# A non-local block: theta of all blocks projected at once, six of them kept in DRAM

**Profiler page.** One profiled execution on the slowest core, in us unless ns is written; L12 is line 12 of the kernel. 1 busy time (PEld: TensorE's weight loads), 2 busy tenths in 40 slices (PEclk: granted clock), 3 DMA queues, 4 the chain that ended last, 5 costly groups with the idle time before them and its releaser, 6 DMA issues. The chain is left out here.

```text
span 2623.2 us, 40553 instructions
## 1 busy us (share of the span) xinstructions
PE 2386.1 (91%) x10378; PEld 1889.0 (72%) x10378; DVE 2132.6 (81%) x4165; ACT 1782.6 (68%) x2833; POOL 1273.4 (49%) x932
## 2 busy tenths in 40 slices
PE   8999999999999999999999999999999978666655
PEld 6777777878787878787878787878787765544443
DVE  7888888888888888888888888888888876755555
ACT  1767686868585867676767676776768686655554
POOL 4456555656555555555556565656555546000000
PEclk9999999999999999999999999999999989987787
DMA  3213131212122221212121212121313128899999
GB/s 119 93 45 101 45 102 41 92 53 80 55 75 69 68 74 53 84 60 85 60 76 49 93 52 89 52 93 44 101 44 101 41 68 266 299 405 400 399 401 371
DMA packets 167444, 321.13 MB, mean 122 GB/s; under 512 B 11744, under 2 KB 12384, under 8 KB 167264
## 3 DMA queue, kind: packets, MB, share of 16 engines
q1 hardware_dynamic: 114272, 218.79, 24.9%
q10 hardware_dynamic: 52992, 100.68, 10.1%
HBM read 218.76 MB, written 100.66 MB: 122 GB/s over the span
## 5 line engine op out<-in xcount | busy, mean ns | idle before, releaser
L1188 POOL TENSOR_TENSOR ring_lo<-scores,ring_hi 128x512 fp32r<-128x512 f32 x512 | 722.0, 1411 | 514.4 <-ACT ring_hi L654 496.8
L654 ACT ACTIVATE ring_hi<-scores 128x512 fp32r<-128x512 f32 x1016 | 611.4, 623 | 273.0 <-PE ty_ps L429 256.1
L920 DVE TENSOR_SCALAR_CACHE_REDUCE scores<-f_ps 128x512 f32<-128x512 f32 x1024 | 682.5, 683 | 114.2 <-POOL ring_lo L1188 85.7
L927 DVE TENSOR_TENSOR ring_lo<-scores,ring_hi 128x512 fp32r<-128x512 f32 x512 | 535.8, 1047 | 97.5 <-ACT ring_hi L654 94.6
L636 ACT ACTIVATE scores<-scores,neg_max 128x2048 f32<-128x2048 f32 x256 | 511.1, 1997 | 12.4 <-ACT y L685 8.7
L427 PE MATMUL ty_ps<-ring_hi,gn_lo 128*128 128x512 f32 x1024 | 419.6, 410 | 23.9 <-DVE gn_lo L971 13.6
L427 PE MATMUL f_ps<-th_hi,phi_lo 128*128 128x512 f32 x992 | 403.6, 407 | 27.1 <-DVE scores L920 24.1
L428 PE MATMUL ty_ps<-ring_lo,gn_hi 128*128 128x512 f32 x1024 | 403.5, 394 | 0.0
L429 PE MATMUL ty_ps<-ring_hi,gn_hi 128*128 128x512 f32 x1024 | 403.3, 394 | 0.0
L1176 POOL TENSOR_TENSOR xm_lo<-x_raw,xm_hi 128x512 fp32r<-128x512 f32 x192 | 253.4, 1320 | 299.8 <-ACT xm_hi L664 299.8
L429 PE MATMUL f_ps<-th_hi,phi_hi 128*128 128x512 f32 x992 | 389.8, 393 | 0.0
(11 more groups left out here) (141 smaller groups left out, 3984.7 us busy)
## 6 DMA issues: line engine op xcount, KB each, us to landing
x_raw<-x_dram SPq DMA_DIRECT2D x194, 512.0 KB, 3.6
scores<-x_dram SPq DMA_DIRECT2D x126, 512.0 KB, 15.3
out_dram<-scores ACTq DMA_DIRECT2D x126, 512.0 KB, 8.5
y_dram<-y ACTq DMA_DIRECT2D x128, 256.0 KB, 2.0
scores<-y_dram SPq DMA_DIRECT2D x62, 512.0 KB, 15.8
x_raw<-x_dram SPq DMA_DIRECT2D x64, 256.0 KB, 3.1
out_dram<-x_raw ACTq DMA_DIRECT2D x2, 512.0 KB, 8.3
x_raw<-y_dram SPq DMA_DIRECT2D x1, 512.0 KB, 4.3
```

The lines of the kernel that those rows point to most:

```text
L654: nc.scalar.activation(ring_hi[:, slot(j), :], exp_tile(k, j), ACT.Identity).then_inc(p_hi_made, 1)
L920: nc.vector.tensor_scalar(exp_tile(k, j), f_ps[:, j % 4, :], 1.0, None, ALU.mult, ALU.max, accum_out=block_max[:, j, k:k + 1]).then_inc(f_ ...
L927: nc.vector.tensor_tensor(ring_lo[:, slot(j), :], exp_tile(k, j), f32(ring_hi[:, slot(j), :]), ALU.subtract).then_inc(p_lo_dve, 1)
L1188: nc.gpsimd.tensor_tensor(ring_lo[:, slot(j), :], exp_tile(k, j), f32(ring_hi[:, slot(j), :]), ALU.subtract).then_inc(p_lo_pool, 1)
```

**Timings so far.**

| | us |
|---|---|
| median of 3 runs | 2621.51 |
| the profiled execution's own time | 2625.36 |
| its span in the trace | 2623.2 |
| PE busy (matmuls) | 2386.1 (91%) |
| DVE busy | 2132.6 (81%) |
| ACT busy | 1782.6 (68%) |
| POOL busy | 1273.4 (49%) |
| one image, from its projections to those of the next | 136.67 |

**Reference program.**

```python
g_x = maxpool2(conv1x1(x, g_w, g_b)).reshape(b, inter, -1).transpose(0, 2, 1)
theta_x = conv1x1(x, theta_w, theta_b).reshape(b, inter, -1).transpose(0, 2, 1)
phi_x = maxpool2(conv1x1(x, phi_w, phi_b)).reshape(b, inter, -1)
f = jnp.einsum('bni,bis->bns', theta_x, phi_x)
f_div_C = jax.nn.softmax(f, axis=1)
y = jnp.einsum('bns,bsi->bni', f_div_C, g_x)
...
wy = conv1x1(y, W_w, W_b)
mean = wy.mean(axis=(0, 2, 3))
var = ((wy - mean[None, :, None, None]) ** 2).mean(axis=(0, 2, 3))
...
return wy + x
```

**Change tried.** Theta of all eight blocks is made in the projections, from the split of x that phi and g use. Of blocks 0 and 1 it is split at once and kept in SBUF. Of blocks 2 to 7 ScalarE writes it as float32 with its bias to one of two tiles `th32`, SyncE stores it to columns of `y_dram` and loads it back during the main stage, where ScalarE makes the high part and GpSimd the low part. The second load of x and its splits are gone. x has two buffers instead of three, and the blocks are taken in their natural order. Six instead of four low parts of the scaled g, and eight instead of six high parts ahead of the last block's phi, are made within the projections, and the sums of y and the Gram matrix are added up in the main stage of the next image.

```diff
-        x_raw = sb("x_raw", [P, 3, CH, NB])
-        xm_hi = sb("xm_hi", [P, NB], F32R)
-        xm_lo = sb("xm_lo", [P, NB], F32R)
-        th_hi = sb("th_hi", [P, NB], F32R)
-        th_lo = sb("th_lo", [P, NB], F32R)
+        x_raw = sb("x_raw", [P, 2, CH, NB])
+        th32 = sb("th32", [P, 2, NB])
+        th_hi = sb("th_hi", [P, 2, NB], F32R)
+        th_lo = sb("th_lo", [P, 2, NB], F32R)
...
-        LOADS = K + K - 2
-        BUF = [(i + 1) % 3 if i < K else (i - K) % 3 for i in range(LOADS)]
+        LOADS = K
+        BUF = [i % 2 for i in range(LOADS)]
...
+            def store_th(b, k):
+
+                sp.wait_ge(th_staged, kept(b, k) + 1)
+                sp.dma_start(th_cols(b, k), th32[:, k % 2, :]).then_inc(th_out[k % 2], 16)
+
+            def load_th(b, k):
+
+                if k < 4:
+                    wait_th_stored(sp, b, K - 2 + k % 2)
+                else:
+                    sp.wait_ge(th_lo_pool, kept(b, k - 2) + 1)
+                sp.dma_start(th32[:, k % 2, :], th_cols(b, k)).then_inc(th_in[k % 2], 16)
+
+            def loads(b, following):
+
+                for i in range(2, K):
+                    load(b, i)
+                    if i >= 5:
+                        store_th(b, i - 3)
+                for k in range(K - 3, K):
+                    store_th(b, k)
+                if following is not None:
+                    load(following, 0)
+                    load(following, 1)
+                for k in range(2, K):
+                    load_th(b, k)
...
-            def theta_early(b, k):
-
-                wait(pe, th_lo_made, blk(b, k))
-                x_hi, x_lo = proj_x(ORDER[k])
+            def theta(b, k):
+
+                if k in (1, 2):
+                    wait(pe, th_lo_made, 2 * b + k)
+                else:
+                    wait(pe, th_staged, kept(b, k) if k else b * KEPT)
+                x_hi, x_lo = proj_x(k)
                 split_product(t_ps, weights(0, x_hi, x_lo), True, True).then_inc(theta_mm, 1)
 
-            def theta_half(b, k, c):
-
-                wait(pe, xlo_theta, b * (2 * (K - 2)) + (2 * (k - 2) + c + 1))
-                if c == 0:
-                    wait(pe, th_lo_made, blk(b, k))
-                split_product(t_ps, [(w_hi[:, c, 0, :], w_lo[:, c, 0, :], xm_hi[:, :], xm_lo[:, :])],
-                              c == 0, c == CH - 1).then_inc(theta_mm if c == CH - 1 else theta_half_mm, 1)
...
@@ PE, projections
-                    if k in ORDER[:2]:
-                        theta_early(b, ORDER.index(k))
+                    theta(b, k)
                     if k:
                         transpose_g(b, k - 1)
...
@@ ACT
+            def stage_theta(b, k):
+
+                wait(act, theta_mm, blk(b, k) + 1)
+                if k < 4:
+                    wait(act, th_lo_pool, b * KEPT)
                 else:
-                    wait(act, theta_half_mm, b * (K - 2) + (k - 1))
-                nc.scalar.activation(xm_hi[:, :], x_raw[:, BUF[i], c, :], ACT.Identity).then_inc(xhi_theta, 1)
...
+                    wait_th_stored(act, b, k - 2)
+                nc.scalar.activation(th32[:, k % 2, :], t_ps, ACT.Identity, bias=bias[:, 0:1]).then_inc(th_staged, 1)
+
+            def kept_theta_hi(b, k):
+
+                wait(act, th_in[k % 2], b * (8 * KEPT) + 16 * ((k - 2) // 2 + 1))
+                wait(act, f_mm, tile(b, k - 1, 0))
+                nc.scalar.activation(theta_tile(k)[0], th32[:, k % 2, :], ACT.Identity).then_inc(th_hi_made, 1)
...
@@ ACT, projections
                     if e is not None and k == K - 1:
-                        for j in range(6):
+                        for j in range(J):
                             scaled_g_hi(e, 0, j)
...
@@ DVE, projections and main
-                    if e is not None and k == K - 1:
-                        scaled_g_lo(e, 0, 0)
-                        scaled_g_lo(e, 0, 1)
                     pool_g(b, k)
                     if k >= 1:
                         copy_gT(b, k - 1)
-                    if k == 0:
-                        theta_lo(b, 0)
...
+                    if k < 2:
+                        theta_lo(b, k)
...
+                    if e is not None and k == K - 1:
+                        for j in range(4):
+                            scaled_g_lo(e, 0, j)
...
-                    scaled_g_lo(e, 0, 2)
-                    scaled_g_lo(e, 0, 3)
+                    scaled_g_lo(e, 0, 4)
+                    scaled_g_lo(e, 0, 5)
...
@@ POOL
-            def theta_x_lo(b, k, c):
-                wait(pool, xhi_theta, b * (2 * (K - 2)) + (2 * (k - 2) + c + 1))
-                nc.gpsimd.tensor_tensor(xm_lo[:, :], x_raw[:, BUF[K + k - 2], c, :], f32(xm_hi[:, :]),
-                                        ALU.subtract).then_inc(xlo_theta, 1)
+            def kept_theta_lo(b, k):
+
+                wait(pool, th_hi_made, blk(b, k) + 1)
+                hi, lo = theta_tile(k)
+                nc.gpsimd.tensor_tensor(lo, th32[:, k % 2, :], f32(hi), ALU.subtract).then_inc(th_lo_pool, 1)
```

More of the change, by code:

```diff
@@ L41, in nonlocal_block_kernel @@
     HN = HK * NB
+    TURN = 2
+    KEPT = K - 2
     assert IC == P and C == 2 * P and J == K == 8 and N == K * NB
@@ L83, in nonlocal_block_kernel @@
         pivot = sb("pivot", [P, 2])
-        y_sum = sb("y_sum", [P, K])
+        y_sum = sb("y_sum", [P, 2, K])
         y_sums = sb("y_sums", [P, K])
@@ L125, in nonlocal_block_kernel @@
         y2 = [scores[:, 2 * CH:2 * CH + 2, n * NB:(n + 1) * NB] for n in range(NBUF)]
-        spare = [x_raw[:, u, :, :] for u in range(3)]
+        spare = [x_raw[:, u, :, :] for u in range(2)] + [th32[:, :, :]]
         spare += [gT[:, B % 2, :, :].rearrange("p (h a) i -> p h (a i)", h=2)]
@@ L154, in nonlocal_block_kernel @@
         w_split_lo = sem("w_split_lo")
-        x_in = [sem(f"x_in{i}") for i in range(3)]
+        x_in = [sem(f"x_in{i}") for i in range(2)]
+        th_staged = sem("th_staged")
+        th_out = [sem(f"th_out{i}") for i in range(2)]
+        th_in = [sem(f"th_in{i}") for i in range(2)]
         y_out = sem("y_out")
         xhi_proj = sem("xhi_proj")
-        xhi_theta = sem("xhi_theta")
         xlo_proj = sem("xlo_proj")
         xlo_proj_dve = sem("xlo_proj_dve")
-        xlo_theta = sem("xlo_theta")
-        theta_half_mm = sem("theta_half_mm")
         phi_mm = sem("phi_mm")
@@ L179, in nonlocal_block_kernel @@
         th_lo_made = sem("th_lo_made")
+        th_lo_pool = sem("th_lo_pool")
         f_stored = sem("f_stored")
@@ L236, in slot @@
             return j % 4
-        ORDER = (0, K - 1) + tuple(range(1, K - 1))
-        LOADS = K + K - 2
-        BUF = [(i + 1) % 3 if i < K else (i - K) % 3 for i in range(LOADS)]
+        LOADS = K
+        BUF = [i % 2 for i in range(LOADS)]
         def former_load(i):
@@ L264, in wait_x_lo, with kept, wait_th_stored, th_cols @@
         def wait_x_lo(eng, b, i):
[L266 to L271, removed]
+            eng.wait_ge(xlo_proj, blk(b, i) + 1)
+            if i in DVE_X:
+                eng.wait_ge(xlo_proj_dve, b * len(DVE_X) + (DVE_X.index(i) + 1))
+        def kept(b, k):
+            return b * KEPT + (k - 2)
+        def wait_th_stored(eng, b, k):
+            wait(eng, th_out[k % 2], b * (8 * KEPT) + 16 * ((k - 2) // 2 + 1))
+        def th_cols(b, k):
+            return y_dram[b, :, k * NB:(k + 1) * NB]
         PLACE = (0, 1, "G", 0, 1, "G", 0, 1)
@@ L286, in wait_proj_x_free @@
             if former:
-                wait(eng, g_mm, blk(b, former[-1] + 1))
-                if former[-1] == 0:
-                    wait(eng, theta_mm, blk(b, 0) + 1)
+                wait(eng, theta_mm, blk(b, former[-1]) + 1)
             elif not (isinstance(b, int) and b < 2):
                 wait(eng, y_mm, tile(b - 1, 0, 0) - (2 if PLACE[k] == 0 else 0))
-            elif isinstance(b, int) and b == 1 and PLACE[k] == 1:
-                wait(eng, f_mm, tile(1, 0, 0))
         def exp_tile(k, j):
@@ L303, in last_image, with theta_tile @@
             return isinstance(v, int) and v == B - 1
[L305 to L309, removed]
+        def theta_tile(k):
+            return th_hi[:, k % 2, :], th_lo[:, k % 2, :]
         def y_bank(v, k):
@@ L351, in load @@
             def load(b, i):
-                k = i if i < K else ORDER[i - K + 2]
-                cols = slice(k * NB, (k + 1) * NB)
+                cols = slice(i * NB, (i + 1) * NB)
                 former = former_load(i)
@@ L372, in _ @@
             sp.dma_start(chans[:, :, :], chan.rearrange("(c p) t -> p c t", p=P)).then_inc(W_arrived, 16)
[L373 to L377, removed]
+            loads(0, 1)
+            with sp.Fori(1, B - 1) as b:
+                loads(b, b + 1)
+            loads(B - 1, None)
             def load2(t, n, part):
@@ L393, in _ @@
             sp.wait_ge(y_out, 16 * ((1 + IMGS) * K))
-            sp.wait_ge(xlo_theta, B * (2 * (K - 2)))
+            sp.wait_ge(th_lo_pool, B * KEPT)
+            sp.wait_ge(xlo_proj, B * K)
```

(97 more changed lines are left out.)

14 lines of the change are left out of this document (3 added, 11 removed).

**Estimate beforehand.** TensorE was taken to bound the kernel, so its idle time decides: 2.2 us recovered less 1.4 lost is 0.8 us per image, 12 us over 15 images, plus some 6 us in the first: 2603 us, range 2572 to 2634.

**Effect.** New time over old: 0.9821, so faster.

The changed kernel takes 2574.49 us (median of 4 runs, 2573.31 to 2575.16), against 2621.66 us of the kernel before on the same chip: ratio 0.9821, 95% interval 0.9807 to 0.9835. It is 47.2 us faster.

What follows compares the result with a forecast made beforehand.

Steps and rivals of the forecast that it cites:

- No matmul goes, 8.2 us of theta move from stage to stage, idle time of TensorE decides: Projections and main stage: 36 theta matmuls per image change stage, 8.2 us less and 8.2 us more; only TensorE's idle time counts.
- VectorE no longer limits a projection block, 1.2 us per image: Projections: with 4.4 us of TensorE work per block against VectorE's 3.6, 6 x 0.2 = 1.2 us per image recovered.
- The first image brings 6 us, as its main stage has scores alone: First image, whose main stage has scores alone: some 6 us gained, besides 12 us over 15 images.
- VectorE's list at the start of the main stage gets shorter, 1 us per image: Start of main stage: VectorE loses two products and one theta split, some 1.5 us, 1 us counted as gain.
- The third load comes late, a loss of 1 us per image: Projections: with two x buffers block 2's copy comes some 2 us later; TensorE waits for theta 0's split, about 1 us lost.
- The fourth main block gets tight, a loss of 0.4 us: Fourth block of the main stage: VectorE gets tight, 0.4 us lost per image.
- The strongest way to slower: Late third load stalls TensorE 2 to 3 us, clock falls, 1.5 us more: 2 us per image, 2650 us; slower 0.23.

**Why the prediction was right in its direction and 2.5 times too small.**

Main cause: the change is two changes. One moves theta into the projections. The other moves the place where ScalarE and VectorE jump back to the start of their loop over the images (the turn of the loop) from ahead of the first main block, where TensorE waits for VectorE, to behind the second, where VectorE has time to spare. With the turns put back where they were, the changed kernel took 2601.47 us, 21.4 us less than before; the moved turns are worth the other 25.8 of the 47.2 us. The forecast, 2603 us, was 18.6 us of gain and did not count the turns at all.

That 18.6 us is close to the 21.4 us of theta alone is in part luck. The forecast had 0.8 us per image, as 1.2 in the projections, 1.0 at the start of the main stage, less 1.0 for a late load and 0.4 for the fourth main block. With the turns put back an image gained 1.17 us (136.62 to 135.45), but as 1.1 in the projections and 1.2 in the last seven main blocks, less 1.1 in the first: three of the four terms were off, and their errors largely cancelled.

Point by point:

- No matmul goes, 8.2 us of theta move from stage to stage, idle time of TensorE decides. Right: the projections grew by 6.84 us, which is 8.2 less recovered time, and TensorE issues 10378 matmuls in both.
- VectorE no longer limits a projection block, 1.2 us per image. Right, and 1.4 us came back, though not as six times 0.2: four of the block distances gave back 0.3 to 0.4 us each (from 3.22 to 4.24 us with 1.37 us more matmuls, for one), the others nothing.
- The first image brings 6 us, as its main stage has scores alone. Right: it went from 86.85 to 80.65 us.
- VectorE's list at the start of the main stage gets shorter, 1 us per image. This is the step that failed. The first block did get 1.77 us shorter, but with the turns put back it was 16.33 us long, 1.1 us longer than before, though VectorE's list was the shorter one. In the prediction TensorE's idle time at that place was read as too much work for VectorE. Most of it was a gap of 1.0 to 1.3 us in which VectorE stood for nothing that the profile shows, at the turn of its loop, in images 3 to 14 and not in 1, 2 and 15. With the turns moved in the kernel before, and nothing else, the block took 13.99 us, and in the changed kernel 13.42 us: of the 1.77 us the move alone gives 1.20, and at most 0.6 are left for the shorter list. The new place of the turn is in the code of the change, as main(b + 1, b, range(TURN), b - 1), and the prediction put it at nothing.
- The third load comes late, a loss of 1 us per image. This failed too. The load is late (VectorE waits 1.98 us for it in image 7) and TensorE waits 0.69 us for the split of theta 0 behind it. But in the kernel before TensorE waited 0.69 us in the same stretch, for the split of y, and that wait is gone. From the start of the projections to the second transpose of g the time rose by 2.73 us, which is the twelve matmuls that joined it. With a third x buffer given back the kernel took 2572.13 us, no measurable gain, because the earlier copy of that block runs beside GpSimd and takes 1.78 us instead of 0.69, and because TensorE's wait for ring_lo, the low part of the exponentials, grew at the start of the main stage as that for theta 0 shrank.
- The fourth main block gets tight, a loss of 0.4 us. Wrong in sign: it fell from 14.09 to 12.10 us, by 1.99 for 1.37 us of matmuls. The fifth did stay 0.6 us above the three behind it (12.49 against 11.88 us), but that came from ScalarE's turn behind the second block: with ScalarE's turn alone put back the fourth and fifth took 11.88 and 11.87 us.
- The strongest way to slower was a late third load that stalls TensorE 2 to 3 us and lowers its clock. At the load it did not happen (0.7 us of waiting, full clock). A stall of this kind did come at the start of the main stage, with the turn in its old place. With both turns put back, in eight of images 3 to 14 the granted clock fell to half (1.2 instead of 2.4 GHz) for 3.4 us in the first block, behind a wait of TensorE of 2.2 to 3.0 us; those blocks took 16.8 us on average and the other four, with waits of 2.2 to 2.9 us, 15.4. With VectorE's turn alone put back it fell in every image. In the kernel before it fell in eight images, for 15.4 against 14.9 us. In the changed kernel it fell in images 1 and 2 and in no later one.

The two parts help each other, so how the 47.2 us divide depends on which comes first: moving the turns gained 9.1 us in the kernel before and 25.8 us in the new one. In the old one the wait for ring_lo took over part of what the turn had cost. In the new one the gap at the turn was longer (1.94 against 1.15 us), and VectorE comes later even without it: to the first copy of scores 5.3 us after the first score, against 4.6 us in the kernel before with its turns moved, as a split ahead of it takes 1.6 instead of about 1.0 us. With the turns at their old place it was 7.3 against 5.7 us.

**What to carry to other kernels.**

Where a loop turns on each engine is a choice like any other. Compare an iteration inside the loop with one written out ahead of it: a wait that only the first kind has, and that the profile puts down to "issue", points at the turn, and moving the turn tells, by starting the loop's body at a point where that engine has slack. Turn each engine where it is idle anyway; here ScalarE's turn cost the first main block nothing, and VectorE's cost most there. And when work that is off the path is taken away, count for the sum only the waits of the bounding engine, each with the one that stands right behind it and takes over.

**What the runs showed of the hardware.**

- The gap at VectorE's turn ahead of the first main block was 1.0 to 1.3 us in the kernel before and 1.6 to 2.6 us in the kernels with the new code and the turn in the same place; in the same place without a turn there was none. By the Trainium skill, page "Runtime: NRT & Kernel Launch", section "Instruction fetch mechanics", a taken branch to code outside the small window that the sequencer holds has to wait for a DMA that fetches it. The gap fits that in kind, but no run here shows whose fetch it was: the profile's queue for instructions had 158 packets in the kernel before and 98 in the changed one, and also 98 with VectorE's turn alone put back, where the gap was 2.1 us on average.
- With VectorE's turn alone put back the kernel was 18 us slower than with VectorE's and ScalarE's. The gap was about as long (2.1 and 1.9 us); 10 us of it are the fourth and fifth blocks (12.09 and 12.49 us against 11.88), which go with ScalarE's turn in all kernels with the new code, and the rest is the first block (16.86 and 16.33 us), with the clock lowered in every image instead of most.
- In the first main block the granted clock fell, from 2.4 to 1.2 GHz for 3.4 us (once 6.8), behind some waits of TensorE and not behind others of the same length. Of images 3 to 14 of the kernel before it fell in eight, behind 1.7 to 1.9 us of waiting for scores, and not in the four with 1.6 to 1.7 us. With VectorE's turn alone put back it fell in all twelve (2.3 to 3.0 us). In the changed kernel, whose waits there are 0.8 and 0.5 us, it fell in none of the twelve, but it fell in images 1 and 2 (1.1 and 0.9 us, 1.0 and 0.8 us), where the same waits in the five other kernels with the new code left it full. With a third x buffer it fell in images 5, 9 and 13, behind a wait of 2.02 us, and in none of the nine with 0.9 and 0.5 us.
